# Both score runs of an attention step placed behind the next queries' matmuls, with the two element-wise engines re-ordered to match

## The chip, the cores and the metric

The kernel runs on one core of one Trainium2 chip. The metric is the device time of one execution in microseconds; of several runs the median is taken. Its engines have one instruction stream each: TensorE (PE in the rows, PEld for its weight loads), VectorE (DVE), ScalarE (ACT), GpSimd (POOL) and SyncE (SP), which here only issues transfers. They meet through semaphores: an instruction that waits holds up all that stands behind it in its own stream.

## The reference

Eight batches of 128 tokens, 512 channels. One cross-attention block with 32 query heads and 4 key/value heads of 128 channels each, then a routed linear layer; both are added to the residual.

```python
x = x + xattn(layernorm(x), ctx)     # x, ctx: (8, 128, 512)
#   hidden = concat(ctx, latents);  q = latents @ Wq;  k, v = hidden @ Wk, hidden @ Wv
#   scores = q k^T / sqrt(128);  out = softmax(scores) v;  out @ Wo
x = x + ffn(layernorm(x))
#   routing = softmax(xf @ gate_w.T)            (8 experts)
#   in_scale, out_scale = routing @ in_channel_scale, routing @ out_channel_scale
#   xf * in_scale @ sign(weight).T * out_scale + bias
```

All in fp32. The kernel splits each matmul operand into a high and a low part and adds three products (high x high, low x high, high x low).

## The kernel before

First, keys and values of all batches are projected and parked in HBM, and the queries of the first four heads are made. Then comes the part that the change touches: 8 quads of 4 heads (`number(g, qd)` is the quad's number, 0 to 7), each of 8 steps, one for each batch `t`. A step handles batch `t` of its quad in three phases that lie `LEAD = 3` steps apart:

- **Scores, three steps ahead** (`ahead`): `scores(*ahead, p)` for the pairs of heads `p` = 0 and 1, six matmuls of 256 columns each, into `s_bank[p]`. VectorE takes each row's maximum (`row_max`, L1361), ScalarE the exponential (`exps`, L973), VectorE turns the result (`turn`, L1381, into `p_turned`) and inverts the sums (`row_recip`, L1367 and L1371). SyncE parks the turned tile in HBM (`p_park`) and reads it back in another layout (`p_low`).
- **One step ahead**: ScalarE makes the high part of the probabilities (`p_half`, L822 `p_high<-p_low`), GpSimd the low part (`p_rest`, L683).
- **Now**: `attend` (L1804, six matmuls of 512 columns: four on `p_high`, two on `p_low`), `o_scale` (VectorE, L1395), `o_half` (ScalarE, L822 `oT<-bank`), `o_rest` (VectorE, L1184), `project_out` (L1839, twelve matmuls, which waits for `o_half` and `o_rest`), and `accumulate` (VectorE, L1388, which waits for the end of `project_out`).

Beside these, each step of a quad but the last makes part of the next quad's queries by `q_product` (L1765): seven products in a scheme of Strassen's kind. Steps 0 to 5 have twelve such matmuls of 512 columns, steps 6 and 7 only six. VectorE adds the products up (`c11_add`, `u2_add`, `u3_add`, `c21_add`, `c22_add`, `c12_add`), ScalarE and VectorE split each finished query tile `k` (`c_half(q, k)`, L953, and `c_rest(q, k)`, L1303). The scores of the next quad's batch 0, pair 1, which step 5 issues, wait for `c_rest(q + 1, 3)` of the same step. When a quad changes, ScalarE makes the high part of four blocks of Wo (`wo_half`, L822 `wo_pair<-raw_b`; the first three at the head of step 0), GpSimd their low part (`wo_rest`, L722) and, behind these in its stream, step 0's `p_rest`. In the last but one quad, steps 5 and 6 each end with one `sgn` on VectorE (L1483).

All order is written out by hand: each engine has a function `step`, and what stands in it is the order of that engine's stream.

Of the kernel before, what the change touches and what calls it, by code (L numbers as in the profile page):

```python
# [27 lines left out]
def xattn_ffn(nc, x, ct, wq, wk, wv, wo, ffn_wt, ffn_b, gate_t, cs, out):  # L28
# [30 lines left out]
    with es:  # L59
# [226 lines left out]
        def quad_after(g, qd, k):  # L286

            return (g, qd + k) if qd + k < QUADS else (g + 1, qd + k - QUADS)

        def step_after(g, qd, t, k):  # L290

            return (g, qd, t + k) if t + k < B else (*quad_after(g, qd, 1), t + k - B)
# [15 lines left out]
        def number(g, qd):  # L308

            return g * QUADS + qd  # L310
# [507 lines left out]
        def _(act):  # L818
# [121 lines left out]
            def c_half(q, k):  # L940


                h, half, src = c_units[k]
                if k in (0, 1):
                    act.wait_ge(c11_added, 2 * (q - 1) + k + 1)
                elif k in (2, 3):
                    act.wait_ge(c21_added, 2 * (q - 1) + k - 1)
                elif k in (4, 5):
                    act.wait_ge(c22_added, 2 * (q - 1) + k - 3)
                else:  # L950
                    act.wait_ge(c12_added, 2 * (q - 1) + k - 5)
                act.wait_ge(s_ready[h // 2], B * (q - 1) + HALF * (half + 1) + 1)
                nc.scalar.activation(qT[:, HI, h, half * 512:(half + 1) * 512], src[:, :], ACT.Copy,  # L953
                                     scale=SCALE).then_inc(proj_hi, 1)

            def p1_copy(q, h):

                act.wait_ge(x_ready, 8 * (q - 1) + h + 1)
                if q >= 2:
                    act.wait_ge(c22_added, 2 * (q - 2) + h + 1)  # L960
                else:
                    act.wait_ge(xs_lo, 3)
                copy(q_tmp[:, 0, h], x_bank[h][:, :]).then_inc(p1_copied, 1)

            def exps(g, qd, t, p, first=False):

                act.wait_ge(max_ready[p], steps(g, qd, t + 1))
                act.wait_ge(turned[p], steps(g, qd, t))
                if not first:
                    act.wait_ge(rsum_ready, steps(g, qd, t - 1))  # L970
                for j in range(2):
                    h = 2 * p + j
                    ins = nc.scalar.activation(prob[:, p, j], s_bank[p][:, j * KEYS:(j + 1) * KEYS],  # L973
                                               ACT.Exp, bias=nmax[:, p, j:j + 1],
                                               accum_out=esum[:, t % 2, h:h + 1])
                ins.then_inc(exp_ready[p], 1)

            def p_half(g, qd, t, first=False):

                act.wait_ge(p_in[t % 2], 16 * pairs(g, qd, t))  # L980
                if not first:
                    act.wait_ge(av_ready, steps(g, qd, t))
                    act.wait_ge(p_lo, steps(g, qd, t))
                copy(p_high[:, :].rearrange("p i c q -> p (i c q)"),
                     p_low[:, t % 2].bitcast(fp32).rearrange("p i c q -> p (i c q)")).then_inc(p_hi, 1)
# [72 lines left out]
            def step(g, qd, t, last):  # L1058
                final, ahead = last and qd == QUADS - 1, step_after(g, qd, t, LEAD)
                q = number(g, qd)  # L1060
                if t == 0 and not final:
                    wo_half(g, qd, 0)
                    wo_half(g, qd, 1)
                    wo_half(g, qd, 2)
                o_half(g, qd, t)
                if t == 0 and not final:
                    wo_half(g, qd, 3)
                if final:
                    p_half(*step_after(g, qd, t, 1))
                exps(*ahead, 0)  # L1070
                if not final:
                    p_half(*step_after(g, qd, t, 1))
                if not final:
                    for k in {2: (0, 1), 6: (4,), 7: (6,)}.get(t, ()):
                        c_half(q + 1, k)
                exps(*ahead, 1)
                if q == 0 and t == 0:
                    act.wait_ge(proj_ready, PRE_UNITS + UNITS)
                    copy(x_block(0, 1)[:, HI], q_tmp[:, 1]).then_inc(t1_hi, 1)
                if not final:  # L1080
                    for u in {0: (2,) if q else (), 1: (3,) if q else (2, 3), 2: (4,), 3: (5,), 4: (6,)}.get(t, ()):
                        left_half(q + 1, u)
                if t in (5, 6) and not last:
                    left_half(q + 2, t - 5)
                if not final:
                    if t == 0:
                        p1_copy(q + 1, 0)
                        p1_copy(q + 1, 1)
                    for k in {4: (2, 3), 6: (5,), 7: (7,)}.get(t, ()):
                        c_half(q + 1, k)  # L1090
                if q + 1 == LAST and t in (5, 6):
                    wo_half(g, qd + 1, 2 * (t - 5))
                    wo_half(g, qd + 1, 2 * (t - 5) + 1)
# [85 lines left out]
        def _(dve):  # L1179
# [178 lines left out]
            def row_max(g, qd, t, p):  # L1358

                dve.wait_ge(s_ready[p], steps(g, qd, t + 1))  # L1360
                nc.vector.tensor_reduce(nmax[:, p], s_bank[p][:, :].rearrange(  # L1361
                    "p (h k) -> p h k", h=2), AX.X, ALU.max, negate=True).then_inc(max_ready[p], 1)
# [123 lines left out]
            def step(g, qd, t, last):  # L1486
                final, ahead = last and qd == QUADS - 1, step_after(g, qd, t, LEAD)
                q = number(g, qd)
                if t == 5 and not final:
                    c_rest(q + 1, 2)  # L1490
                o_scale(g, qd, t)
                row_max(*ahead, 0)
                o_rest(g, qd, t)
                if final:
                    sgn(2)
                if t == 0 and q >= 1:
                    c_rest(q, 6)
                if not final:
                    if t == 3:
                        c_rest(q + 1, 1)  # L1500
                    if t == 5:
                        c_rest(q + 1, 3)
                    if t == 6:
                        c22_add(q + 1, 1)
                    if t == 7:
                        c_rest(q + 1, 4)
                turn(*ahead, 0)
                row_max(*ahead, 1)
                if t == 0 and q >= 1:
                    c_rest(q, 7)  # L1510
                if not final:
                    if t == 1:
                        c11_add(q + 1, 0)
                        c11_add(q + 1, 1)
                    if t == 2:
                        u2_add(q + 1, 0)
                        u2_add(q + 1, 1)
                        c_rest(q + 1, 0)
                    if t == 3:
                        u3_add(q + 1, 0)  # L1520
                        u3_add(q + 1, 1)
                    if t == 4:
                        c21_add(q + 1, 0)
                        c21_add(q + 1, 1)
                    if t == 5:
                        c22_add(q + 1, 0)
                    if t == 6:
                        c12_add(q + 1, 0)
                    if t == 7:
                        c12_add(q + 1, 1)  # L1530
                        c_rest(q + 1, 5)
                turn(*ahead, 1)
                row_recip(*ahead)
                if not final:
                    accumulate(g, qd, t)
                if q + 1 == LAST and t in (5, 6):
                    sgn(t - 5)

# [93 lines left out]
        def _(pe):  # L1632
# [80 lines left out]
            for u in range(G * NHALF):  # L1713

                g, half = divmod(u, NHALF)
# [220 lines left out]
            def step(g, qd, t, last):  # L1936
                final, ahead = last and qd == QUADS - 1, step_after(g, qd, t, LEAD)
                attend(g, qd, t)
                scores(*ahead, 0)
                if not final:  # L1940
                    q = number(g, qd) + 1
                    if t < PRODUCTS - 1:
                        q_product(q, t, (0, 1))
                    else:
                        q_product(q, PRODUCTS - 1, (t - (PRODUCTS - 1),))
                scores(*ahead, 1)
                if final:
                    project_first(g, qd, t, (0, 1))
                    project_out(g, qd, t, (2, 3))
                else:  # L1950
                    project_out(g, qd, t, (0, 1, 2, 3))
# [119 lines left out]
```

## Time and profile before

| | us |
|---|---|
| median of 3 runs (650.15 to 650.57) | 650.15 |
| the profiled execution | 650.22 |
| its span in the trace | 648.4 |
| TensorE busy in the span | 641.4 (99%) |
| VectorE busy | 484.1 (75%) |
| GpSimd busy | 395.7 (61%) |
| ScalarE busy | 372.3 (57%) |
| DMA queue q1, share of 16 engines | 71.6% |

The granted TensorE clock is full over the whole span. A busy TensorE in these records is not one at its peak: the end of a matmul is modelled, and starts of neighbours lie closer than their lengths. So the distance between starts is read, not the length.

### The profile page before, as it was taken

Reading aid. Unit: us, or ns where it says so; the run is one execution under the profiler, and the core shown is the slowest. Engines: PE = TensorE matmul, PEld = TensorE weight load, DVE = VectorE, ACT = ScalarE, POOL = GpSimd, SP = SyncE. Lnnn points to the kernel's source line nnn. Section 1 sums busy time; section 2 is a strip of 40 time slices with the busy share of each in tenths; the row PEclk is TensorE's granted clock in tenths of the full one; section 3 lists DMA queues with packets and bytes.
Section 4 is the critical chain, followed back from the end, with each engine's and each line's share of the span. In section 5 each row is a group of like instructions: output and inputs, shape, how many; then the busy total and the mean of one; then the engine's idle time right before and its main releaser. Section 6 shows DMA issues by size and latency. Waiting matters only on the chain.

```text
span 648.4 us, 10949 instructions
## 1 busy us (share of the span) xinstructions
PE 641.4 (99%) x3243; PEld 541.1 (83%) x3243; DVE 484.1 (75%) x913; ACT 372.3 (57%) x917; POOL 395.7 (61%) x314
## 2 busy tenths in 40 slices
PE   8999999999999999999999999999999999999997
PEld 6888888888888888888888888888888888878876
DVE  5752234668887888788878887888788788989866
ACT  4443323765576467556755575567556755656643
POOL 6556663585595459545854585467546756664686
PEclk9999999999999999999999999999999999999999
DMA  8948555777878787778777877777778787676602
GB/s 299 352 184 298 214 201 204 243 266 257 281 248 287 247 280 263 274 254 275 267 258 263 278 252 269 262 274 260 257 266 277 264 291 269 239 255 241 209 32 87
DMA packets 97163, 162.10 MB, mean 250 GB/s; under 512 B 9168, under 2 KB 50384, under 8 KB 96080
## 3 DMA queue, kind: packets, MB, share of 16 engines
q1 hardware_dynamic: 96816, 161.00, 71.6%
q8 instruction: 27, 0.44, 0.3%
q10 hardware_dynamic: 288, 0.39, 0.2%
q14 instruction: 32, 0.26, 0.1%
HBM read 108.81 MB, written 52.56 MB: 249 GB/s over the span
## 4 chain that ended last, share of the span: by engine, by line
PE 93%; DVE 3%; DMA 2%; issue 1%; ACT 1%; DVEq 0%; ACTq 0%; SPq 0%
PE bank L1839 24%; PE bank L1641 23%; PE bank L1765 20%; PE bank L1804 12%; PE bank L1697 6%; PE bank L1915 2%; PE bank L1674 1%; PE bank L1864 1%; DMA p_low<-p_park 1%; PE bank L1820 1%; DMA p_park<-p_turned 1%; PE bank L1651 1%; DVE nmax L1361 0%; DMA raw_a<-in_Wv 0%; PE bank L1883 0%
## 5 line engine op out<-in xcount | busy, mean ns | idle before, releaser
L683 POOL TENSOR_TENSOR p_low<-p_low,p_high 128x1024 fp32r<-128x1024 f32 x64 | 154.0, 2407 | 167.0 <-ACT p_high L822 167.0
L1839 PE MATMUL bank<-wo_pair,oT 128*128 128x512 f32 x672 | 163.0, 391 | 0.1
L973 ACT ACTIVATE prob<-bank,nmax 128x256 f32<-128x256 f32 x256 | 118.9, 471 | 72.1 <-DVE nmax L1361 66.9
L1839 PEld LDWEIGHTS bank<-wo_pair,oT 128*128 128x128 f32 x672 | 122.6, 188 | 23.4 <-issue 0.3
L1641 PEld LDWEIGHTS bank<-kg,qT 128*128 128x128 f32 x768 | 107.9, 190 | 9.5 <-issue 0.2
L1361 DVE TENSOR_REDUCE nmax<-bank 128x2 f32<-128x512 f32 x128 | 87.4, 685 | 37.7 <-PE bank L1641 37.0
L1641 PE MATMUL bank<-kg,qT 128*128 128x256 f32 x768 | 111.5, 282 | 0.0
L1381 DVE STREAM_TRANSPOSE p_turned<-prob 128x512 f32<-128x512 f32 x128 | 90.2, 706 | 26.2 <-ACT prob L973 19.6
L822 ACT ACTIVATE oT<-bank 128x512 fp32r<-128x512 f32 x64 | 38.3, 599 | 111.7 <-DVE bank L1395 111.7
L1765 PE MATMUL bank<-xT,wq_ring 128*128 128x512 f32 x336 | 82.8, 392 | 0.0
L713 POOL TENSOR_TENSOR wq_ring<-raw_a,wq_ring 128x512 fp32r<-128x512 f32 x42 | 54.5, 1297 | 27.7 <-ACT wq_ring L822 27.7
L1765 PEld LDWEIGHTS bank<-xT,wq_ring 128*128 128x128 f32 x336 | 60.9, 189 | 11.1
L1804 PE MATMUL bank<-p_high,vg 128*128 128x512 f32 x256 | 68.7, 390 | 0.0
L822 ACT ACTIVATE p_high<-p_low 128x1024 fp32r<-128x1024 f32 x64 | 67.6, 1057 | 0.0
L1765 PE MATMUL bank<-x_sum,wq_ring 128*128 128x512 f32 x252 | 61.1, 391 | 0.0
L1804 PEld LDWEIGHTS bank<-p_high,vg 128*128 128x128 f32 x256 | 47.9, 188 | 9.7
L1765 PEld LDWEIGHTS bank<-x_sum,wq_ring 128*128 128x128 f32 x252 | 46.0, 188 | 8.7
L1184 DVE TENSOR_TENSOR stage<-bank,stage 128x512 fp32r<-128x512 f32 x32 | 21.8, 686 | 40.1 <-ACT stage L822 40.1
L973 ACT ACTIVATION_READ_ACCUMULATOR prob<-bank,nmax 128x1 f32 x256 | 50.5, 197 | 0.0
L1184 DVE TENSOR_TENSOR oT<-bank,oT 128x512 fp32r<-128x512 f32 x64 | 44.3, 692 | 0.9
L1388 DVE TENSOR_TENSOR acc<-bank,acc 128x512 f32<-128x512 f32 x64 | 43.2, 674 | 0.6 <-PE bank L1839 0.6
L822 ACT ACTIVATE stage<-bank 128x512 fp32r<-128x512 f32 x32 | 19.0, 598 | 41.6 <-PE bank L1641 28.7
(134 smaller groups left out, 972.3 us busy)
## 6 DMA issues: line engine op xcount, KB each, us to landing
p_park<-p_turned SPq DMA_DIRECT2D x64, 512.0 KB, 3.5
p_low<-p_park SPq DMA_DIRECT2D x64, 512.0 KB, 5.4
kg<-k_park SPq DMA_DIRECT2D x64, 256.0 KB, 2.9
vg<-v_park SPq DMA_DIRECT2D x64, 256.0 KB, 3.4
raw_a<-in_Wq SPq DMA_DIRECT2D x32, 256.0 KB, 4.9
v_park<-stage SPq DMA_DIRECT2D x8, 1024.0 KB, 4.5
raw_b<-in_Wo SPq DMA_DIRECT2D x32, 256.0 KB, 4.0
k_park<-stage SPq DMA_DIRECT2D x8, 1024.0 KB, 3.9
```

The lines of the kernel that those rows point to most:

```text
L683: nc.gpsimd.tensor_tensor(part, part.bitcast(fp32), p_high[:, :].rearrange("p i c q -> p (i c q)"), ALU.subtract).then_inc(p_lo, 1)
L713: nc.gpsimd.tensor_tensor(slot[:, LO], q_left[u], slot[:, HI], ALU.subtract).then_inc(wq_lo, 1)
L822: return nc.scalar.activation(dst, src, ACT.Copy)
L973: ins = nc.scalar.activation(prob[:, p, j], s_bank[p][:, j * KEYS:(j + 1) * KEYS], ACT.Exp, bias=nmax[:, p, j:j + 1], accum_out=esum[:, t ...
L1184: return nc.vector.tensor_tensor(dst, a, b, ALU.subtract)
L1361: nc.vector.tensor_reduce(nmax[:, p], s_bank[p][:, :].rearrange("p (h k) -> p h k", h=2), AX.X, ALU.max, negate=True).then_inc(max_ready[p ...
L1381: nc.vector.transpose(turned_place(j)[:, :, 2 * p:2 * p + 2, :].rearrange("p k h q -> p h k q"), prob[:, p].rearrange("p h (k e) -> p h k ...
L1388: nc.vector.tensor_tensor(acc[:, t], wo_bank[:, :], acc[:, t], ALU.add).then_inc(acc_ready, 1)
L1641: last = nc.tensor.matmul(dst, left(a, c), right(b, c), start=(n == 0), stop=(n == 3 * chunks - 1))
L1765: last = nc.tensor.matmul((x_bank if piled else proj_bank)[h][:, :], left[:, a, c, h * P:(h + 1) * P], right[:, b, c, :], start=(n == 0), ...
L1804: last = nc.tensor.matmul(av_bank[:, :], vg[:, j % 2, vs, kc, :], ps[:, :, kc, :], start=(n == 0), stop=(n == 3 * KC - 1))
L1839: last = nc.tensor.matmul(wo_bank[:, :], oT[:, s, h, :], out_weights(g, qd)[:, w, h, :], start=((s, w) == TERMS[0] and h == 0), stop=((s, ...
```

## The change

In every step but those of the last quad, TensorE issues `attend`, then the step's `q_product`, then both pairs' scores in one run of twelve, then `project_out`. Before, the first pair's scores stood ahead of `q_product` and the second behind it. ScalarE makes `p_half`, some of the query copies and, in step 0, the two `p1_copy`, ahead of both `exps`. VectorE does all its work on the queries right behind `o_rest`, then both `row_max`, then `turn` of pair 0, `accumulate`, `turn` of pair 1 and `row_recip`. Step 0 of the last quad keeps its order, but `c_rest(q, 7)` moves up behind `c_rest(q, 6)`; its later steps are not touched. No instruction is added or removed.

```diff
@@ ScalarE, step
                 if t == 0 and not final:
                     wo_half(g, qd, 3)
-                if final:
-                    p_half(*step_after(g, qd, t, 1))
-                exps(*ahead, 0)
-                if not final:
-                    p_half(*step_after(g, qd, t, 1))
+                p_half(*step_after(g, qd, t, 1))
                 if not final:
                     for k in {2: (0, 1), 6: (4,), 7: (6,)}.get(t, ()):
                         c_half(q + 1, k)
+                    if t == 0:
+                        p1_copy(q + 1, 0)
+                        p1_copy(q + 1, 1)
+                exps(*ahead, 0)
                 exps(*ahead, 1)
...
                 if not final:
-                    if t == 0:
-                        p1_copy(q + 1, 0)
-                        p1_copy(q + 1, 1)
                     for k in {4: (2, 3), 6: (5,), 7: (7,)}.get(t, ()):
@@ VectorE, step
                 o_scale(g, qd, t)
-                row_max(*ahead, 0)
+                if final:
+                    row_max(*ahead, 0)
                 o_rest(g, qd, t)
                 if final:
                     sgn(2)
                 if t == 0 and q >= 1:
                     c_rest(q, 6)
-                if not final:
-                    if t == 3:
-                        c_rest(q + 1, 1)
-                    if t == 5:
-                        c_rest(q + 1, 3)
-                    if t == 6:
-                        c22_add(q + 1, 1)
-                    if t == 7:
-                        c_rest(q + 1, 4)
-                turn(*ahead, 0)
-                row_max(*ahead, 1)
-                if t == 0 and q >= 1:
                     c_rest(q, 7)
                 if not final:
...
                     if t == 5:
+                        c_rest(q + 1, 3)
                         c22_add(q + 1, 0)
                     if t == 6:
+                        c22_add(q + 1, 1)
                         c12_add(q + 1, 0)
                     if t == 7:
+                        c_rest(q + 1, 4)
                         c12_add(q + 1, 1)
                         c_rest(q + 1, 5)
+                    row_max(*ahead, 0)
+                    row_max(*ahead, 1)
+                turn(*ahead, 0)
+                if final:
+                    row_max(*ahead, 1)
+                else:
+                    accumulate(g, qd, t)
                 turn(*ahead, 1)
                 row_recip(*ahead)
-                if not final:
-                    accumulate(g, qd, t)
@@ TensorE, step
                 attend(g, qd, t)
-                scores(*ahead, 0)
-                if not final:
+                if final:
+                    scores(*ahead, 0)
+                else:
                     q = number(g, qd) + 1
                     if t < PRODUCTS - 1:
                         q_product(q, t, (0, 1))
                     else:
                         q_product(q, PRODUCTS - 1, (t - (PRODUCTS - 1),))
+                    scores(*ahead, 0)
                 scores(*ahead, 1)
```

The line numbers of the changed kernel are 3 to 5 lower at the same instruction. TensorE's stream in step 6 of the first quad, before:

```order
L1804 MATMUL bank<-p_high,vg 128x512 x4
L1804 MATMUL bank<-p_low,vg 128x512 x2
L1641 MATMUL bank<-kg,qT 128x256 x6
L1765 MATMUL bank<-xT,wq_ring 128x512 x6
L1641 MATMUL bank<-kg,qT 128x256 x6
L1839 MATMUL bank<-wo_pair,oT 128x512 x12
```

and after:

```order
L1799 MATMUL bank<-p_high,vg 128x512 x4
L1799 MATMUL bank<-p_low,vg 128x512 x2
L1760 MATMUL bank<-xT,wq_ring 128x512 x6
L1636 MATMUL bank<-kg,qT 128x256 x12
L1834 MATMUL bank<-wo_pair,oT 128x512 x12
```

The scores' two runs of six have become one of twelve, and the queries stand ahead of them. VectorE's stream in the same step 6, from `o_scale` to the last instruction of the step, before:

```order
L1395 TENSOR_TENSOR bank<-bank,r_all 128x512
L1361 TENSOR_REDUCE nmax<-bank 128x2
L1184 TENSOR_TENSOR oT<-bank,oT 128x512
L1345 TENSOR_TENSOR bank<-bank,q_tmp 128x512
L1348 TENSOR_TENSOR q_tmp<-bank,q_tmp 128x512
L1381 STREAM_TRANSPOSE p_turned<-prob 128x2x8x32
L1361 TENSOR_REDUCE nmax<-bank 128x2
L1355 TENSOR_TENSOR bank<-bank,q_tmp 128x512
L1381 STREAM_TRANSPOSE p_turned<-prob 128x2x8x32
L1367 RECIPROCAL rsum<-esum 128x4
L1371 STREAM_TRANSPOSE r_turned<-rsum 128x32
L1388 TENSOR_TENSOR acc<-bank,acc 128x512
```

and after:

```order
L1392 TENSOR_TENSOR bank<-bank,r_all 128x512
L1181 TENSOR_TENSOR oT<-bank,oT 128x512
L1342 TENSOR_TENSOR bank<-bank,q_tmp 128x512
L1345 TENSOR_TENSOR q_tmp<-bank,q_tmp 128x512
L1352 TENSOR_TENSOR bank<-bank,q_tmp 128x512
L1358 TENSOR_REDUCE nmax<-bank 128x2 x2
L1378 STREAM_TRANSPOSE p_turned<-prob 128x2x8x32
L1385 TENSOR_TENSOR acc<-bank,acc 128x512
L1378 STREAM_TRANSPOSE p_turned<-prob 128x2x8x32
L1364 RECIPROCAL rsum<-esum 128x4
L1368 STREAM_TRANSPOSE r_turned<-rsum 128x32
```

No maximum (`nmax`) stands between `o_scale` and `o_rest` any more, the three query adds stand together ahead of both maxima, and `accumulate` (`acc`) has moved ahead of the second `turn`. VectorE at the head of step 5 of the first quad, from `c_rest(q + 1, 2)` on, before:

```order
L1303 SCALAR_TENSOR_TENSOR qT<-bank,qT 128x512
L1395 TENSOR_TENSOR bank<-bank,y 128x512
L1361 TENSOR_REDUCE nmax<-bank 128x2
L1184 TENSOR_TENSOR oT<-bank,oT 128x512
L1303 SCALAR_TENSOR_TENSOR qT<-bank,qT 128x512
```

and after, from the last three instructions of step 4 on:

```order
L1378 STREAM_TRANSPOSE p_turned<-prob 128x2x8x32
L1364 RECIPROCAL rsum<-esum 128x4
L1368 STREAM_TRANSPOSE r_turned<-rsum 128x32
L1300 SCALAR_TENSOR_TENSOR qT<-bank,qT 128x512
L1392 TENSOR_TENSOR bank<-bank,y 128x512
L1181 TENSOR_TENSOR oT<-bank,oT 128x512
L1300 SCALAR_TENSOR_TENSOR qT<-bank,qT 128x512
```

Here the maximum ahead of `o_rest` is gone, and step 4 now ends with a `turn` and `row_recip` where it ended with `accumulate`.

## Rows read from the trace of the kernel before

**Rows 1.** The page: busy time, share of the span, instructions of each engine.

```profile
PE 641.4 (99%) x3243; PEld 541.1 (83%) x3243; DVE 484.1 (75%) x913; ACT 372.3 (57%) x917; POOL 395.7 (61%) x314
```

**Rows 2.** Timeline of TensorE, quad 2, step 6 on: start, length, instructions.

```profile
299.94 1.07 PE L1804 MATMUL bank<-p_high,vg 128*128 128x512 f32 x4
...
301.30 0.88 PE L1641 MATMUL bank<-kg,qT 128*128 128x256 f32 x6
...
304.11 2.91 PE L1839 MATMUL bank<-wo_pair,oT 128*128 128x512 f32 x12
306.86 1.07 PE L1804 MATMUL bank<-p_high,vg 128*128 128x512 f32 x4
...
313.78 1.07 PE L1804 MATMUL bank<-p_high,vg 128*128 128x512 f32 x4
...
322.97 0.62 PE L1804 MATMUL bank<-p_low,vg 128*128 128x512 f32 x2
```

**Rows 3.** Timeline of TensorE ahead of the first quad: twelve scores in one run.

```profile
111.96 1.59 PE L1641 MATMUL bank<-kg,qT 128*128 128x256 f32 x12
113.39 2.91 PE L1641 MATMUL bank<-xT,wq_ring 128*128 128x512 f32 x12
```

**Rows 4.** Timeline of VectorE, the same steps 6 and 7; in brackets idle time before.

```profile
300.14 0.69 DVE L1388 TENSOR_TENSOR acc<-bank,acc 128x512 f32<-128x512 f32 x1
301.50 0.70 DVE L1395 TENSOR_TENSOR bank<-bank,r_all 128x512 f32<-128x512 f32 x1 [0.67 <-PE bank L1804]
...
302.86 0.69 DVE L1184 TENSOR_TENSOR oT<-bank,oT 128x512 fp32r<-128x512 f32 x1
303.47 0.69 DVE L1345 TENSOR_TENSOR bank<-bank,q_tmp 128x512 f32<-128x512 f32 x1
...
307.03 0.71 DVE L1381 STREAM_TRANSPOSE p_turned<-prob 128x512 f32<-128x512 f32 x1 [0.47 <-ACT prob L973]
...
307.97 0.65 DVE L1388 TENSOR_TENSOR acc<-bank,acc 128x512 f32<-128x512 f32 x1
308.54 0.69 DVE L1395 TENSOR_TENSOR bank<-bank,y 128x512 f32<-128x512 f32 x1
```

**Rows 5.** Timeline: a maximum on VectorE, and ScalarE behind it to step 0.

```profile
305.29 0.65 DVE L1361 TENSOR_REDUCE nmax<-bank 128x2 f32<-128x512 f32 x1
...
305.98 0.47 ACT L973 ACTIVATE prob<-bank,nmax 128x256 f32<-128x256 f32 x1 [0.58 <-DVE nmax L1361]
...
306.89 0.62 ACT L822 ACTIVATE wq_ring<-raw_a 128x512 fp32r<-128x512 f32 x1
...
312.41 0.48 ACT L973 ACTIVATE prob<-bank,nmax 128x256 f32<-128x256 f32 x1
...
313.80 1.68 ACT L822 ACTIVATE wo_pair<-raw_b 128x512 fp32r<-128x512 f32 x3
```

**Rows 6.** Timeline of GpSimd, step 0 of quad 3.

```profile
314.51 5.06 POOL L722 TENSOR_TENSOR wo_pair<-raw_b,wo_pair 128x512 fp32r<-128x512 f32 x4 [0.20 <-ACT wo_pair L822]
319.53 2.40 POOL L683 TENSOR_TENSOR p_low<-p_low,p_high 128x1024 fp32r<-128x1024 f32 x1
```

**Rows 7.** Timeline of both engines, quad 6's step 7 and the last quad's start.

```profile
564.40 0.87 PE L1641 MATMUL bank<-kg,qT 128*128 128x256 f32 x6
564.57 0.69 DVE L1184 TENSOR_TENSOR oT<-bank,oT 128x512 fp32r<-128x512 f32 x1
...
565.41 2.97 PE L1839 MATMUL bank<-wo_pair,oT 128*128 128x512 f32 x12
568.22 1.07 PE L1804 MATMUL bank<-p_high,vg 128*128 128x512 f32 x4
...
569.88 0.70 DVE L1395 TENSOR_TENSOR bank<-bank,r_all 128x512 f32<-128x512 f32 x1
```

**Rows 8.** DMA issues from 299 to 320 us: count, KB, median us to landing.

```profile
p_park<-p_turned SPq DMA_DIRECT2D x3, 512.0 KB, 4.4
p_low<-p_park SPq DMA_DIRECT2D x3, 512.0 KB, 5.1
```

More of the change, by code:

```diff
@@ L1519, in step @@
                     if t == 3:
+                        c_rest(q + 1, 1)
                         u3_add(q + 1, 0)
```

## The prediction

> **What bounds the kernel now.** The page comes first: TensorE is busy for 99% of the span, VectorE for 75% [rows 1]. A share says nothing about order, so the second view is TensorE's timeline over one change of quads. There one reads starts: step 6 runs from 299.94 to 306.86 and step 7 to 313.78, 6.92 us each, and inside them every group starts where the one before lets it [rows 2]. A step with twelve query matmuls takes 8.28 by the same pieces. So time can be lost wherever another engine comes late to TensorE, and gained only in TensorE's own pace. The third view is VectorE's timeline beside it, which shows how much room there is: `o_rest` of step 6 starts at 302.86 and lasts 0.69, `project_out` starts at 304.11 [rows 2, 4]. That is 0.56 us of room, and in quad 6, where an `sgn` is added, it is already used up: `o_rest` ends at 564.57 + 0.69 = 565.26, and `project_out`, which was due at 564.40 + 0.71 = 565.11, starts at 565.41 [rows 7]. This stall gives two prices: TensorE goes on 0.15 us after VectorE's end, and the twelve matmuls behind a stall take 2.81 (to 568.22) instead of 2.75 (304.11 to 306.86), 0.06 more [rows 2, 7].
>
> Below, times in a step count from the start of its `attend`, as step + time. I take 0.60 us for a slot of VectorE between two full-size operations (302.86 to 303.47 is 0.61, 307.97 to 308.54 is 0.57) [rows 4].
>
> **TensorE's own pace: a gain of 1.1 us.** Twelve matmuls of 512 columns behind a score run take 2.75, but `attend`, six of them behind other 512-column ones, 1.36 (299.94 to 301.30), so twelve such take 2.72. Twelve scores in one run took 113.39 - 111.96 = 1.43, hence 0.71 for six [rows 2, 3]. A full step before: 1.36 + 0.71 + 2.75 + 0.71 + 2.75 = 8.28; after: 1.36 + 2.72 + 1.43 + 2.75 = 8.26. A short one goes from 6.92 to 6.90. Times 56 steps: -1.1 us.
>
> [...]
>
> **VectorE's new order in a full step: later, but covered.** `accumulate` can't start before `project_out` ends: it starts at step + 0.20 of the next step (300.14 against 299.94) [rows 2, 4]. Now the second `turn` and `row_recip` are queued behind it, so they start at + 0.80, where before they were done by then. From a `turn` to the instruction behind `row_recip` it is 0.94 (307.03 to 307.97) [rows 4]. So `o_scale` starts at 0.80 + 0.94 = + 1.74 instead of 301.50 - 299.94 = + 1.56. In a full step `project_out` is due at + 5.51 and 0.18 us of lateness is hidden.
>
> **Step 5: the scores wait for `c_rest(q + 1, 3)`, 0.4 us.** There `c_rest(q + 1, 2)` takes the slot at + 1.74, `o_scale` moves to + 2.34, `o_rest` comes 1.36 behind it (ScalarE's `o_half` lies between; 301.50 to 302.86), at + 3.70, and `c_rest(q + 1, 3)` at + 4.31; with 0.69 for itself, like its neighbours, and 0.15 to TensorE that is + 5.15. Pair 1's scores are due at 1.36 + 2.72 + 0.71 = + 4.79. The stall is 0.36 + 0.06, about 0.4. No row shows a stall ahead of a score run, so the price is bounded by the stall in quad 6: 0.2 if the signal's 0.15 were hidden, 0.6 if the refill of a run with short columns cost that 0.15 once more on top. I take the middle, the price as it was seen there.
>
> **Steps 6 and 7: VectorE needs more than the step, 0.63 us.** Before, a maximum filled the wait for `o_half`, and query work the wait for the exponentials. Now both waits stand empty. From step 6's `o_scale` at + 1.74: `o_rest` after 1.36; three adds and the first maximum, each a slot later, so the maximum 3.78 behind `o_scale`; its exponential 0.69 later (305.29 to 305.98), the `turn` 1.05 after that (to 307.03) [rows 4, 5]. The `turn` therefore starts 5.52 behind `o_scale`. Then `accumulate` 0.60 later, the other `turn` 0.60, and 0.94 to the next `o_scale`: 7.66 in all, where the step has 6.90. It arrives at 1.74 + 7.66 - 6.90 = step 7 + 2.50, instead of 308.54 - 306.86 = + 1.68. Its `o_rest` ends at 2.50 + 1.36 + 0.69 = + 4.55, TensorE goes on at + 4.70, and was due at 1.36 + 1.36 + 1.43 = + 4.15. Stall: 0.55 + 0.06, say 0.6. In step 6 itself `o_rest` ends at + 3.79 and nothing waits.
>
> **The change of quads: ScalarE and GpSimd follow, 1.0 us.** Step 7's chain is the same 3.78 to the maximum, which stands at 2.50 + 3.78 = + 6.28; exponentials + 6.97, the second pair 0.91 later (305.98 to 306.89), + 7.88. From there to the first `wo_half` it was 1.39 (312.41 to 313.80), so + 9.27. Step 0 starts at 6.90 + 0.61 = 7.51, so `wo_half` comes at step 0 + 1.76, where it came at + 0.02. GpSimd's four `wo_rest` follow 0.71 later, `p_rest` 5.02 behind them and lasts 2.40 [rows 6]: + 9.89, with the 0.15 + 10.04. The two `p_low` matmuls of the next `attend` are due at 322.97 - 313.78 = + 9.19. Stall: 0.85; the last head's Wo is late on the way too, so two refills, 0.12. Six times (quads 1 to 6; the last quad has no `wo_half` here). Bounds: 0 if ScalarE got the Wo blocks in ahead of the exponentials, which its order forbids; 1.6 if parked tiles come late as well.
>
> **Quad 6 and the last quad: 3 us more.** The two `sgn` add a slot each at the ends of steps 5 and 6. Step 6's `o_scale` starts at + 2.34, and `project_out` waits until 2.34 + 1.36 + 0.69 + 0.15 = + 4.54 instead of + 4.15: 0.45 with its refill. Step 7's starts at 2.34 + 7.66 + 0.60 - 7.35 = + 3.25, `project_out` at + 5.45: 1.36. With step 5's 0.4 that is 2.2, less the 0.36 already paid there: 1.85. The last quad's first `o_scale` comes at 3.25 + 7.66 - 8.26 = + 2.65 instead of 569.88 - 568.22 = + 1.66 [rows 7]. TensorE waits for it there, 1.0; the earlier `c_rest(q, 7)` adds up to a slot ahead of a `turn`, of which I take 0.3. Together 3.1.
>
> **Sum.** Six quads x (0.4 + 0.6) = 6.0; six changes of quads x 1.0 = 6.0; 3.1; pace -1.1: +14.0 us. On the profiled execution's 650.22, which lies 0.07 from the median of the runs, that gives 664.2 us.
>
> **The rivals.** A measurement of this kernel can tell about 0.2% (1.3 us) from no change.
>
> *Everything stays covered* (other side). If step 7's `o_scale` starts no later than + 1.95 (4.15 - 0.15 - 0.69 - 1.36), `project_out` doesn't wait, and ScalarE is early enough for the Wo blocks. VectorE would have to do step 6 in 7.1 instead of 7.66. For it: VectorE is 75% busy. Against it: the two empty waits, 1.36 - 0.60 = 0.76 and 5.52 - 3.78 - 1.20 = 0.54 us, follow from the order. With the gain alone: 649.1 us, no change that can be told. Chance 0.1.
>
> *The change of quads is hidden*, as GpSimd catches up or ScalarE is not as late: 664.2 - 6.0 = 658.2. For it: all lateness must pass through three engines. Chance 0.2.
>
> *Parked tiles come late too.* The second `turn` now ends at 0.80 + 0.71 = + 1.5 of the next step; before, it ended ahead of `accumulate`'s + 0.20, so it parks over 1.3 us later. Park and fetch take 4.4 + 5.1 [rows 8], so the tile lands 11.0 behind that step's start: + 2.8 in the step behind a full one, about when `p_half` wants it (`o_half` behind an `o_scale` at + 1.74), and + 4.1 in step 7. A full step hides more than a microsecond of waiting there, since its `attend` needs the tile only 4 to 5 us later; a short one hardly does. If transfers also lengthen by 1 us, I charge each of the seven changes 0.6 of it: 668.4. Against it: the amount moved is the same. Chance 0.15.
>
> My forecast has the other 0.55. The range of 655 to 671 takes in the second and third rivals and the bounds of the two largest terms. Slower by over 0.2%: 0.55 + 0.2 + 0.15 = 0.90. Of the first rival's 0.1, 0.06 is no change and 0.04 faster, should the pace gain more than reckoned.
>
> **What the changed profile would show.** Twelve queries behind `attend` in 2.72 and a score run in 1.43, if the pace is right. `accumulate` at step + 0.20 with idle time for TensorE ahead of it, the second `turn` right behind. Gaps on TensorE ahead of pair 1's scores in step 5, of `project_out` in step 7, and of `p_low` in step 1, with full steps 1 to 4 free of them: these three places show each term alone. The prediction is wrong if step 7 runs in 6.9 us, or if gaps stand in the plain steps, which would point to the parked tiles.

## The result, and the profile after

The changed kernel takes 665.75 us (median of 4 runs, 665.56 to 667.33); the kernel before, on the same chip, 650.36 (4 runs, 650.15 to 650.71). The ratio is 1.0241, with a 95% interval of 1.0229 to 1.0253: slower by 2.4%. The profiled execution took 665.56, 15.34 more than that of before, and its span is 663.7. The distance from the first `attend` to the last grew by 15.4, so nearly all of the loss lies in the 64 steps.

The page's line on engines says little by itself, since TensorE's 99% [rows 1] has only become 98%:

```profile
PE 648.5 (98%) x3243; PEld 542.3 (82%) x3243; DVE 483.0 (73%) x913; ACT 367.1 (55%) x917; POOL 394.9 (60%) x314
```

The waits name the places. These are TensorE's (engine, tile and line, what it waited for: us in total, times, longest), and then what VectorE and ScalarE wait for behind them:

```profile
PE bank L1834 <- DVE oT L1181: 4.6, 8, 2.1
PE bank L1799 <- POOL p_low L683: 2.8, 6, 0.5
...
DVE oT L1181 <- ACT oT L822: 37.2, 56, 0.7
DVE p_turned L1378 <- ACT prob L973: 29.3, 66, 1.1
...
ACT p_high L822 <- DMA p_low<-p_park: 4.5, 8, 1.2
```

TensorE waits eight times for `o_rest` ahead of `project_out` and six times, once in each change of quads, for GpSimd's `p_low`. VectorE's two empty waits are there too: 56 times, 0.66 us in the mean, for `o_half` ahead of `o_rest`, and the wait for the exponentials ahead of `turn`. Parked tiles come late only eight times.

TensorE's timeline of quad 2 from step 6 on answers to [rows 2] (start, length, instructions; in brackets the idle time before, and who ended it):

```profile
303.85 1.07 PE L1799 MATMUL bank<-p_high,vg 128*128 128x512 f32 x4
...
310.75 1.07 PE L1799 MATMUL bank<-p_high,vg 128*128 128x512 f32 x4
...
315.39 3.00 PE L1834 MATMUL bank<-wo_pair,oT 128*128 128x512 f32 x12 [0.33 <-DVE oT L1181]
318.23 1.07 PE L1799 MATMUL bank<-p_high,vg 128*128 128x512 f32 x4
...
328.16 0.73 PE L1799 MATMUL bank<-p_low,vg 128*128 128x512 f32 x2 [0.45 <-POOL p_low L683]
```

Step 6 takes 310.75 - 303.85 = 6.90 instead of 6.92: the pace. Step 7 takes 318.23 - 310.75 = 7.48, with `project_out` at + 4.64, due at + 4.15. In the step behind the change of quads `p_low` starts 328.16 - 318.23 = 9.93 behind step 0's `attend`. VectorE in the same two steps answers to [rows 4]:

```profile
304.05 0.69 DVE L1385 TENSOR_TENSOR acc<-bank,acc 128x512 f32<-128x512 f32 x1 [0.23 <-PE bank L1834]
...
305.59 0.67 DVE L1392 TENSOR_TENSOR bank<-bank,r_all 128x512 f32<-128x512 f32 x1
306.92 0.69 DVE L1181 TENSOR_TENSOR oT<-bank,oT 128x512 fp32r<-128x512 f32 x1 [0.66 <-ACT oT L822]
...
311.09 0.71 DVE L1378 STREAM_TRANSPOSE p_turned<-prob 128x512 f32<-128x512 f32 x1 [0.49 <-ACT prob L973]
...
313.22 0.67 DVE L1392 TENSOR_TENSOR bank<-bank,y 128x512 f32<-128x512 f32 x1
314.56 0.69 DVE L1181 TENSOR_TENSOR oT<-bank,oT 128x512 fp32r<-128x512 f32 x1 [0.67 <-ACT oT L822]
```

`accumulate` now waits for the end of `project_out` at step 6 + 0.20, and the second `turn` and `row_recip` behind it. `o_scale` of step 6 starts at 305.59 - 303.85 = + 1.74, the next 313.22 - 305.59 = 7.63 later, at + 2.47 of step 7, and with `o_rest` at 314.56 + 0.69 TensorE can go on at 315.39. ScalarE's Wo blocks and GpSimd behind them answer to [rows 5, 6]:

```profile
319.96 1.69 ACT L822 ACTIVATE wo_pair<-raw_b 128x512 fp32r<-128x512 f32 x3
...
320.69 5.05 POOL L722 TENSOR_TENSOR wo_pair<-raw_b,wo_pair 128x512 fp32r<-128x512 f32 x4 [2.30 <-ACT wo_pair L822]
325.71 2.40 POOL L683 TENSOR_TENSOR p_low<-p_low,p_high 128x1024 fp32r<-128x1024 f32 x1
```

The blocks come at step 0 + 1.73, and `p_rest` ends at 325.71 + 2.40 = 328.11, just ahead of the two `p_low` matmuls. One step earlier, step 5 shows the wait inside the score run, as a length (1.90 where twelve scores take 1.59) and on VectorE as the place of `c_rest(q + 1, 3)`, the last row:

```profile
295.29 1.07 PE L1799 MATMUL bank<-p_high,vg 128*128 128x512 f32 x4
...
299.37 1.90 PE L1636 MATMUL bank<-kg,qT 128*128 128x256 f32 x12
```

```profile
297.02 0.65 DVE L1300 SCALAR_TENSOR_TENSOR qT<-bank,qT 128x512 fp32r<-128x512 f32 x1
...
299.55 0.68 DVE L1300 SCALAR_TENSOR_TENSOR qT<-bank,qT 128x512 fp32r<-128x512 f32 x1
```

All this repeats with little change in quads 0 to 5. The place that differs most is step 7 of quad 6 (572.33 to 583.07, 10.74 us, before 7.28; step 6 ahead of it takes 7.52, before 6.92), which answers to [rows 7]: TensorE, VectorE and GpSimd there, and the last quad's first `attend` and `o_scale`.

```profile
572.33 1.07 PE L1799 MATMUL bank<-p_high,vg 128*128 128x512 f32 x4
...
578.75 4.48 PE L1834 MATMUL bank<-wo_pair,oT 128*128 128x512 f32 x12 [2.11 <-DVE oT L1181]
583.07 1.07 PE L1799 MATMUL bank<-p_high,vg 128*128 128x512 f32 x4
```

```profile
574.96 1.67 DVE L1480 SCALAR_TENSOR_TENSOR wq_ring<-raw_a,yf 128x512 fp32r<-128x512 f32 x1
576.56 0.69 DVE L1392 TENSOR_TENSOR bank<-bank,y 128x512 f32<-128x512 f32 x1
...
584.80 0.67 DVE L1392 TENSOR_TENSOR bank<-bank,r_all 128x512 f32<-128x512 f32 x1
```

```profile
573.48 2.61 POOL L722 TENSOR_TENSOR x_sum<-raw_b,x_sum 128x512 fp32r<-128x512 f32 x2
```

Two things stand there that no plain step has. The second `sgn` takes 1.67 us, while GpSimd adds up blocks of Wo until 576.09. And the twelve matmuls of `project_out`, behind a wait of 2.11, take 583.07 - 578.75 = 4.32 instead of 2.81. The windows of that step and of the 3.25 us from the start of its `project_out` on (busy time of PE, PEld, DVE, ACT, POOL; then the granted clock, the DMA share, GB/s) show why:

```profile
572.33:583.07 10.74, 8.63 (x38) 7.10 (x37) 8.79 (x15) 6.98 (x22) 7.90 (x6) 0.84 0.62 213
578.75:582.00 3.25, 3.25 (x8) 2.57 (x9) 2.84 (x5) 1.53 (x7) 3.10 (x2) 0.51 0.94 329
```

The granted clock is 0.84 over the step and 0.51 in the second window: there TensorE ran at 1.2 instead of 2.4 GHz. In the step ahead of this one, and again from 582.00 on, it is 1.00.

Last, quad 0 loses 0.5 us in steps 1 and 2 that no other quad loses. There GpSimd makes the low part of the query weights (`wq_ring`) just before they are used:

```profile
131.72 1.29 POOL L713 TENSOR_TENSOR wq_ring<-raw_a,wq_ring 128x512 fp32r<-128x512 f32 x1
```

```profile
132.32 0.61 PE L1799 MATMUL bank<-p_low,vg 128*128 128x512 f32 x2
133.07 3.01 PE L1760 MATMUL bank<-xT,wq_ring 128*128 128x512 f32 x12
```

The weights are ready at 133.01. Two `p_low` matmuls take 0.45 from start to start of what follows, so the queries could have started at 132.77. Before, six scores (0.71) stood in between.

### The profile page after: what moved, and what is told of

Same layout as the page of the kernel before. It is cut to its first block, busy times and chain, and to the rows that moved or that the text cites. A ratio compares the mean times of both kernels' runs of the same rounds, so it can differ in the third digit from the quotient of the medians.

```text
span 663.7 us, 10949 instructions
## 1 busy us (share of the span) xinstructions
PE 648.5 (98%) x3243; PEld 542.3 (82%) x3243; DVE 483.0 (73%) x913; ACT 367.1 (55%) x917; POOL 394.9 (60%) x314
## 4 chain that ended last, share of the span: by engine, by line
PE 66%; DVE 13%; POOL 8%; issue 7%; ACT 6%; DVEq 0%; ACTq 0%; POOLq 0%
PE bank L1636 18%; PE bank L1834 17%; PE bank L1760 12%; PE bank L1799 6%; PE bank L1692 6%; POOL wo_pair L722 5%; DVE qT L1300 3%; POOL p_low L683 2%; DVE p_turned L1378 2%; DVE bank L1392 2%; ACT prob L973 2%; ACT oT L822 2%; PE bank L1910 2%; DVE nmax L1358 1%; DVE bank L1352 1%
## 5 line engine op out<-in xcount | busy, mean ns | idle before, releaser
L1834 PE MATMUL bank<-wo_pair,oT 128*128 128x512 f32 x672 | 166.0, 396 | 4.6 <-DVE oT L1181 4.6
L1636 PEld LDWEIGHTS bank<-kg,qT 128*128 128x128 f32 x768 | 100.9, 191 | 6.8 <-DVE qT L1300 1.8
L1636 PE MATMUL bank<-kg,qT 128*128 128x256 f32 x768 | 104.5, 284 | 0.4
L1358 DVE TENSOR_REDUCE nmax<-bank 128x2 f32<-128x512 f32 x128 | 83.7, 683 | 2.0 <-PE bank L1636 1.4
L1760 PEld LDWEIGHTS bank<-xT,wq_ring 128*128 128x128 f32 x336 | 63.0, 188 | 13.8 <-POOL wq_ring L713 0.6
L973 ACT ACTIVATION_READ_ACCUMULATOR prob<-bank,nmax 128x1 f32 x256 | 51.9, 203 | 0.0
L722 POOL TENSOR_TENSOR wo_pair<-raw_b,wo_pair 128x512 fp32r<-128x512 f32 x28 | 35.4, 1300 | 15.9 <-ACT wo_pair L822 15.9
```

The costliest lines, as they stand in the source:

```text
L722: nc.gpsimd.tensor_tensor(pair[:, LO, h, :], raw_b[:, h, :], pair[:, HI, h, :], ALU.subtract).then_inc(wo_lo, 1)
L1636: last = nc.tensor.matmul(dst, left(a, c), right(b, c), start=(n == 0), stop=(n == 3 * chunks - 1))
L1760: last = nc.tensor.matmul((x_bank if piled else proj_bank)[h][:, :], left[:, a, c, h * P:(h + 1) * P], right[:, b, c, :], start=(n == 0), ...
L1834: last = nc.tensor.matmul(wo_bank[:, :], oT[:, s, h, :], out_weights(g, qd)[:, w, h, :], start=((s, w) == TERMS[0] and h == 0), stop=((s, ...
```

## The experiments

### The merge alone

Only TensorE's part of the change, on the kernel before.

```diff
@@ TensorE, step
                 attend(g, qd, t)
-                scores(*ahead, 0)
-                if not final:
+                if final:
+                    scores(*ahead, 0)
+                else:
                     q = number(g, qd) + 1
...
+                    scores(*ahead, 0)
                 scores(*ahead, 1)
```

> TensorE's part of the change alone; VectorE and ScalarE keep the order of before. Theory A (the time is lost by VectorE's and ScalarE's new orders, TensorE's merge itself gains 1.1 us): here the first row_max stands ahead of o_rest and now waits for scores that come behind the queries, so o_rest ends at about step + 6.3 instead of + 3.6 and project_out stalls by 1.0 us in each of the 56 steps: about 704 us (695 to 712). That would also show why the orders had to follow. Theory B (the merge makes the first pair late, and that alone is what the changed kernel pays): about 665 us, with the gaps in the same places as in the changed kernel.

Measured: 733.35 (one run), with 650.61 for the kernel before. Neither number: 29 us above the first. TensorE's waits, and its timeline in step 5 of quads 2 and 3, from pair 1's scores on:

```profile
PE bank L1839 <- DVE oT L1184: 38.0, 49, 1.0
PE bank L1641 <- DVE qT L1303: 13.9, 7, 2.0
```

```profile
330.83 1.34 PE L1641 MATMUL bank<-kg,qT 128*128 128x256 f32 x6 [1.98 <-DVE qT L1303]
331.97 4.18 PE L1839 MATMUL bank<-wo_pair,oT 128*128 128x512 f32 x12
335.99 1.08 PE L1804 MATMUL bank<-p_high,vg 128*128 128x512 f32 x4
...
406.47 0.98 PE L1641 MATMUL bank<-kg,qT 128*128 128x256 f32 x6 [1.98 <-DVE qT L1303]
407.28 2.91 PE L1839 MATMUL bank<-wo_pair,oT 128*128 128x512 f32 x12
410.03 1.07 PE L1804 MATMUL bank<-p_high,vg 128*128 128x512 f32 x4
```

The expected wait is there, 49 times, 0.78 us in the mean: VectorE's first maximum, queued ahead of `o_rest`, waits for scores that now come 2.7 us later. What the theory left out is step 5, where pair 1's scores also wait for the `c_rest` behind that `o_rest`: seven times 1.98 us, and in five of the seven the next `project_out` ran slowly, as in quad 2 (335.99 - 331.97 = 4.02 us), in two at its usual pace, as in quad 3 (410.03 - 407.28 = 2.75). The five steps take 4.0 us more than before, the other two 2.4. That is 25 us where the theory had 7, and most of the 29; the other 49 steps take 1.2 us more in the mean, where it had 1.0. So the new orders of VectorE and ScalarE aren't an extra: without them the merge costs five times as much.

### The new orders alone

The rest of the change, with TensorE's stream left as it was.

```diff
@@ TensorE, step: as before
                 attend(g, qd, t)
                 scores(*ahead, 0)
...
@@ ScalarE, step; VectorE, step: as after
```

> VectorE's and ScalarE's new orders alone; TensorE keeps its two score runs of six. Theory A: the gaps ahead of project_out in step 7, of p_low in step 1 and of pair 1's scores in step 5 stay (0.57, 0.9 and 0.3 us), and the gain of 0.02 us a step goes: about 666.8 us (665.5 to 668). Theory B: the gaps go, about 650 us.

Measured: 666.34 (665.07 to 666.73), ratio 1.0236 (1.0219 to 1.0253), the same as the whole change. Step 5 is 0.29 longer than before, step 7 0.53, steps 0 and 1 of a new quad 0.10 + 0.76, and in quads 0 to 4 the others agree with before to 0.01. So the loss is the orders'. One thing differs from the whole change: steps 1 and 2 of quad 0 take 8.28, as before. The 0.5 us there come from the earlier queries. So under the new orders the merge brings its pace and costs these 0.5.

### The short steps' waits filled

The changed kernel, with VectorE's query work of steps 6 and 7 (the same instructions) put where VectorE waits: one piece between `o_scale` and `o_rest` (in step 6 `c22_first`, the first of the two additions of `c22_add`), and `c12_add` between the maxima and `turn`. Only these two steps are edited.

```diff
@@ VectorE, step
                 o_scale(g, qd, t)
                 if final:
                     row_max(*ahead, 0)
+                elif t == 6:
+                    c22_first(q + 1, 1)
+                elif t == 7:
+                    c_rest(q + 1, 4)
                 o_rest(g, qd, t)
...
                     row_max(*ahead, 0)
                     row_max(*ahead, 1)
+                    if t >= 6:
+                        c12_add(q + 1, t - 6)
                 turn(*ahead, 0)
```

> The changed kernel, with VectorE's query work of steps 6 and 7 put into its two empty waits: one operation between o_scale and o_rest, c12_add behind both maxima. Theory A: step 7 needs 6.9 us again, the change of quads loses nothing, step 5's 0.3 stays, quad 6 keeps about 1 us: about 653.3 us (652 to 655). Theory C (late parked tiles hold up p_half and with it the exponentials): the turn of pair 1 is no earlier in the full steps, so little comes back: above 660 us.

Measured: 654.42 (653.71 to 655.9), ratio 1.0061 (1.0046 to 1.0076). Twelve of the fifteen us are gone. TensorE in step 7 of quad 2 and step 0 of the next:

```profile
307.85 1.07 PE L1809 MATMUL bank<-p_high,vg 128*128 128x512 f32 x4
...
312.00 2.91 PE L1844 MATMUL bank<-wo_pair,oT 128*128 128x512 f32 x12
314.75 1.07 PE L1809 MATMUL bank<-p_high,vg 128*128 128x512 f32 x4
...
323.01 1.07 PE L1809 MATMUL bank<-p_high,vg 128*128 128x512 f32 x4
```

Step 7 takes 6.90, with `project_out` at + 4.15, and the new quad's step 0 takes 8.26; step 1 does too. Nothing at the change of quads was edited (neither ScalarE's order nor GpSimd's), and its stall went with VectorE's. So the two empty waits of steps 6 and 7 cause both. Step 5's 0.29 stays, as it should.

### `accumulate` last again

The changed kernel, with `accumulate` back at the end of the step.

```diff
@@ VectorE, step
                 turn(*ahead, 0)
                 if final:
                     row_max(*ahead, 1)
-                else:
-                    accumulate(g, qd, t)
                 turn(*ahead, 1)
                 row_recip(*ahead)
+                if not final:
+                    accumulate(g, qd, t)
```

> The changed kernel with accumulate back at the end of VectorE's step, behind the second turn and row_recip, so that tiles are parked about 1.2 us earlier in full steps. Theory A: step 5's gap goes (-0.3 us, seven times), steps 6 and 7 lose the work that filled the wait for the second pair's exponentials (+0.1 us each time): about 664.1 us (663 to 665.5). Theory C: most of the loss comes back, about 652 us.

Measured: 664.12 (663.98 to 664.61), ratio 1.0208 (1.0193 to 1.0224). Step 5 is back at the pace (8.26), so its wait came from `accumulate`, which held up the second `turn` and what follows. Step 7 grows to 7.63: `o_scale` still comes late, and VectorE now waits 0.20 us for the second exponential, where `accumulate` stood. The rival in which the second `turn` parks its tile too late asked for 652 here; it falls.

### Quad 6's two `sgn` moved

The changed kernel, with both `sgn` behind the two maxima, where VectorE waits for the exponentials.

```diff
@@ VectorE, step
                     row_max(*ahead, 0)
                     row_max(*ahead, 1)
+                    if q + 1 == LAST and t in (5, 6):
+                        sgn(t - 5)
...
                 row_recip(*ahead)
-                if q + 1 == LAST and t in (5, 6):
-                    sgn(t - 5)
```

> The changed kernel with quad 6's two sgn moved from the end of VectorE's steps 5 and 6 into the wait behind the maxima. If quad 6's step 7 was long (3.5 us over) because o_scale came a slot later there, the stall grew past 2 us and the granted clock then fell, this gives: step 6 without a stall, step 7 about 0.8 us over, clock full throughout, together about 3.2 us less: about 662.4 us. If the clock fell for another reason, the half-rate matmuls stay and only about 1.2 us comes back.

Measured: 663.24 (662.97 to 663.5), ratio 1.0191 (1.0177 to 1.0204). TensorE around the same place:

```profile
576.74 2.96 PE L1834 MATMUL bank<-wo_pair,oT 128*128 128x512 f32 x12 [0.59 <-DVE oT L1181]
579.54 1.07 PE L1799 MATMUL bank<-p_high,vg 128*128 128x512 f32 x4
...
583.61 1.16 PE L1815 MATMUL bank<-x_sum,oT 128*128 128x512 f32 x4 [1.11 <-issue]
```

and VectorE's `o_scale` in the last quad's step 0:

```profile
582.20 0.67 DVE L1392 TENSOR_TENSOR bank<-bank,r_all 128x512 f32<-128x512 f32 x1
```

The wait ahead of `project_out` falls from 2.11 to 0.59, its twelve matmuls take 2.80 again, and steps 6 and 7 of quad 6 are 3.7 us shorter. But a wait of 1.11 now stands in the last quad's step 0, which is 0.9 longer than in the changed kernel. The row names no releaser; ScalarE's `o_half`, which waits for the `o_scale` at 582.20, ends at 583.51, 0.10 ahead of TensorE's start. That is why 2.5 us came back, 0.8 less than expected. The lateness of VectorE had been hidden in the changed kernel by TensorE's own.

### All waits filled

The kernel with filled short steps, and besides: `accumulate` last, query work between `o_scale` and `o_rest` in steps 0, 3 and 5 as well, the two `sgn` behind the maxima, and `c_rest(q, 7)` of the last quad where it was before. TensorE and ScalarE stay as in the change.

```diff
@@ VectorE, step
                 if final:
                     row_max(*ahead, 0)
+                elif t == 0 and q >= 1:
+                    c_rest(q, 6)
+                elif t == 3:
+                    c_rest(q + 1, 1)
+                elif t == 5:
+                    c_rest(q + 1, 3)
...
                 o_rest(g, qd, t)
...
```

> TensorE's merged order with VectorE's waits filled in every step: a query operation between o_scale and o_rest where one is ready, c12_add and sgn behind both maxima, accumulate last again, and the last quad's step 0 as before. Theory A (the loss is VectorE's order alone): no gap in steps 1 to 7 of any quad, the gain of 0.02 us a step (1.1) remains, less about 0.5 in quad 0's first three steps, where the earlier queries wait for GpSimd's weights, and quad 6 no longer stalls (0.4 gained): about 649.4 us (648.8 to 650). Theory B (a merged run makes the first pair late whatever VectorE does): above 653 us.

Measured: 650.17 (12 runs, 649.27 to 651.79) against 650.79 for the kernel before on that chip: ratio 0.999 (0.9981 to 1.0), no change that can be told. In quads 2 to 6 every step runs at the pace (8.26 and 6.90), but for step 7 of quad 6 (7.00; before it was 7.28). As TensorE's and ScalarE's new orders are still in, all of the loss but quad 0's was VectorE's order. What stays is quad 0's start (0.5 us in steps 0 and 2), 0.2 in quad 1's first two steps, and 0.5 in step 2 of the last quad.

### All waits filled, quad 0's first steps in the old order

As above, with pair 0's scores ahead of the queries in the first three steps of quad 0.

```diff
@@ TensorE, step
-                if final:
+                early = final or (number(g, qd) == 0 and t < 3)
+                if early:
                     scores(*ahead, 0)
-                else:
+                if not final:
...
+                if not early:
                     scores(*ahead, 0)
                 scores(*ahead, 1)
```

> As the kernel with all waits filled, but TensorE keeps the first pair's scores ahead of the queries in the first three steps of quad 0. If quad 0's loss is the earlier start of the queries, it goes: about 0.5 us below that kernel, 648.9 us. If it has another cause, the time is the same.

Measured: 649.31 (11 runs, 648.92 to 650.34), ratio 0.9979 (0.997 to 0.9987), about 0.2% better than before. Quad 0's first steps are at their old length, so the half microsecond was the earlier queries', and by the last quad 1.3 us are gained. Then 0.8 go again, where ScalarE waits for a parked tile (its row) and TensorE, behind it, for the routing (TensorE's row):

```profile
584.65 1.06 ACT L822 ACTIVATE p_high<-p_low 128x1024 fp32r<-128x1024 f32 x1 [0.77 <-DMA p_low<-p_park]
```

```profile
586.39 0.33 PE L1881 MATMUL bank<-ident,route 128*128 128x128 f32 x1 [0.76 <-DVE route L1181]
```

In both kernels the tile's parking is issued 8.5 us ahead of the end of ScalarE's `o_half`. Parking and fetching it took 3.7 and 4.8 us before, just in time; here they take 2.6 and 6.3. Why the fetch is longer was not tried. The traced execution took 650.13, and its steps are 0.5 us shorter in sum than before; where the rest of the 1.5 us between the medians lies, no trace shows.

## Why the prediction was nearly right, and where it was not

Forecast 664.2, measured 665.75, inside the range. The table sets the terms beside what the changed trace shows, as step lengths against those of before, with the pace of 0.02 a step taken out.

| term | forecast, us | measured, us |
|---|---|---|
| pace, 56 steps | -1.1 | -1.1 |
| step 5, six quads | 2.4 | 6 x 0.30 = 1.8 |
| step 7, six quads | 3.6 | 5 x 0.57 + 0.70 = 3.6 |
| change of quads, six times | 6.0 | 5.5 |
| quad 6, steps 5 to 7 | 1.85 | 4.4 |
| last quad | 1.3 | 0.5 |
| quad 5, step 6 | 0 | 0.2 |
| quad 0's start | 0 | 0.5 |
| sum | 14.0 | 15.4 |

**The pace** is as forecast: plain steps take 8.26 and 6.90 instead of 8.28 and 6.92.

**Steps 6 and 7** came out by the chain itself: `o_scale` at + 1.74 and + 2.47 (forecast + 1.74 and + 2.50), 7.63 apart (7.66), `project_out` at + 4.64 (4.70). The filled kernel shows that the two empty waits are the cause.

**Step 5**: the places on VectorE are those of the working to 0.05, and the price is 0.30 instead of 0.4. `c_rest` ends at 299.55 + 0.68, with the signal's 0.15 that is 300.38; pair 1's scores were due at 299.37 + 0.71 = 300.08. The 0.30 between is the whole loss, so the refill of 0.06 that the working added does not show here. That `accumulate` holds up the rest is shown by putting it last.

**The change of quads**: `wo_half` at + 1.73 (1.76), `p_low` at + 9.93 (10.04), 0.9 instead of 1.0 in all. The working put it down to VectorE's lateness passed on through ScalarE and GpSimd, and filling VectorE's waits removed it.

**Quad 6 is the term that was mis-sized**: 4.4 instead of 1.85. The working gave each `sgn` a slot of 0.60. The second took 1.67, so `o_scale` came at 576.56 - 572.33 = + 4.23 instead of + 3.25, and `project_out` started at + 6.42, 2.27 late instead of 1.30. From the end of that wait TensorE ran at half rate for part of the step, which cost 4.32 - 2.75 = 1.57 instead of a refill of 0.06. So 0.97 and 1.51 are the two parts of it. Moving the `sgn` took both away.

**The last quad** cost 0.5 instead of 1.3, and the forecast's mechanism was there but covered. VectorE's next `o_scale` came 584.80 - 576.56 = 8.24 after the one before, instead of the 7.66 of the working, as `accumulate` ahead of it had to wait for the slow `project_out`. But as TensorE was itself held up by its half rate, the quad began at 583.07, and `o_scale` stood at + 1.73 instead of + 2.65. With the half rate gone, it stood at 582.20 - 579.54 = + 2.66, and the wait of 1.1 came. Those two errors offset each other, which was luck: going by that run, some 0.9 of the 1.5 us that the half rate took in quad 6 would otherwise have been lost one step later. One of the four timed executions of the changed kernel was granted the full clock on average (1.0, the others 0.997) and took 665.82, no less than the median. What the half rate is worth by itself no trace separates. The rest, 0.54 in the last quad's step 1, fits the earlier `c_rest(q, 7)`, priced at 0.3: the step takes 7.53 to 7.55 in the four experiments that keep it there, and 7.00 or 7.01 in the three that have it where it was (before: 6.99), though these differ in other edits too.

**Not foreseen**: quad 0. Queries that come 0.7 us earlier also need their weights 0.7 us earlier, and in quad 0 these leave GpSimd just in time. The working looked at what the run of scores waits for and not at what the moved-up queries wait for. Quad 5's step 6 is 0.19 longer, as its `o_scale` starts 0.22 late on VectorE; what it waits for was not tried.

**The rivals.** *Everything stays covered* fails at step 7, which has its stall. The change of quads isn't hidden: 5.5 of 6.0 are there. Late parked tiles, priced at 4 us more than the forecast, fall too: plain steps are free of waits, and `accumulate` last, which parks them earlier, brings 1.6 us, where its expectation asked for 14 if they caused the loss. With the short steps filled they come late more often (13 times, 7.1 us on ScalarE, against 8 and 4.5), in a kernel that is 11 us faster.

## What to carry to other kernels

An order that groups work by kind leaves the waits inside a chain empty; a few instructions of other work between an operation and its partner on another engine cost nothing there, and here about 0.6 us apiece wherever the engine was already late. When a run is moved up, list what it needs as well as what it makes, at the first use above all. And price each place that differs from the pattern by its own rows: the six alike quads came out 1 us below their forecast in sum, the one odd step missed by 2.5.

## What the runs showed of the hardware

**VectorE and GpSimd held each other up.** `sgn` reads two operands from SBUF. The Trainium skill (SBUF — State Buffer, Who interferes with whom) says that such a VectorE instruction contends with a GpSimd instruction that reads SBUF, and that the later one waits for the whole of the earlier. Where GpSimd came first, beside its additions, the rows agree with that. In the changed kernel GpSimd's pair of additions ends at 573.48 + 2.61 = 576.09, and `sgn`, started at 574.96, ends 0.54 later. With `accumulate` last these are the two rows, VectorE's and GpSimd's:

```profile
573.49 1.39 DVE L1480 SCALAR_TENSOR_TENSOR wq_ring<-raw_a,yf 128x512 fp32r<-128x512 f32 x1
```

```profile
571.72 2.61 POOL L722 TENSOR_TENSOR x_sum<-raw_b,x_sum 128x512 fp32r<-128x512 f32 x2
```

Again `sgn` ends 0.55 behind GpSimd (574.88 and 574.33). In the kernel before `sgn` came first, took its plain 0.68, and GpSimd's pair took 2.82 instead of 2.61, longer by 0.21, half of the 0.42 us in which both ran:

```profile
562.62 0.68 DVE L1483 SCALAR_TENSOR_TENSOR wq_ring<-raw_a,yf 128x512 fp32r<-128x512 f32 x1
```

```profile
562.88 2.82 POOL L722 TENSOR_TENSOR x_sum<-raw_b,x_sum 128x512 fp32r<-128x512 f32 x2
```

One pair of rows does not fit. With the `sgn` moved, the second began while GpSimd made another input, took 0.93 and ended at 572.53, ahead of GpSimd's 572.87 (here GpSimd has one operand):

```profile
571.60 0.93 DVE L1480 SCALAR_TENSOR_TENSOR wq_ring<-raw_a,yf 128x512 fp32r<-128x512 f32 x1
```

```profile
571.37 1.50 POOL L732 TENSOR_SCALAR yf<-yT 128x512 f32<-128x512 f32 x1
```

The price of `sgn` depends on what GpSimd does at that moment, from 0.68 to 1.67 us here.

**TensorE's clock fell behind a wait.** In the changed kernel it fell once, in the wait of 2.11 us; behind the waits of 0.3 to 0.6 it did not. In the merge alone seven equal waits of 1.98 came before step 5's last scores, and in five of them the twelve matmuls of the next `project_out` took longer (4.02 against 2.75 in the two shown); the granted clock of these five steps is 0.86, of all others 1.00. Equal waits of one kernel thus ended either way, and the other forty-nine, of 0.78 in the mean, did not bring it down.
